# Attention, experts and last sums in one piece of program, and an earlier load of the last block's x rows

## The diff under test

The pieces `attend_and_route`, `experts` and `add_up` become one: the experts and the last sums are methods of a class `Experts`, called at the end of each engine's program, and each engine goes on when its own waits are met. SyncE waits for the total counts, the base stores and all scatters before the first slot load, since the experts' buffers lie where buffers of the attention lie. Of the last sums, SyncE loads `acc0` when all adds to `acc0` have landed, and ScalarE loads `acc1` when all adds to `acc1` have. `sum_in` lies where the weights lie, so SyncE also waits for the last output of TensorE. The x rows of the last block go into the half of `attended` that the block before has left, instead of `x_tile`, and GpSimd issues their load when the experts of the block before have been chosen, ahead of its counts.

```diff
@@ build
+        with ExitStack() as before_weights:
+            sum_in = sb(before_weights, "sum_in", [P, NB, NACC, TB, D])
         weights = sb(kernel_scope, "weights", [P, W_KEPT, W_ROW])
@@
+            with ExitStack() as buffers:
+                later = Experts(nc, buffers, kernel_scope, sb, sem, w_packed, w_in, slots_d, acc_d, out, pair, ring,
+                                ident, weights, sum_in)
             with ExitStack() as scope:
                 attend_and_route(nc, scope, sb, sem, x, w_out, e_bias, q_rows_d, k_rows_d, c_masks, c_diagonal, c_eye, c_before,
                                  c_tri, c_slot, c_ids, c_spare, qk_d, v_d, slots_d, acc_d,
-                                 pair, ring, mix, ident, g_t, sg_t, su_t, sd_t, keys, probs, queries, weights, w_in, w_packed)
-        with ExitStack() as scope:
-            experts(nc, scope, sb, sem, w_packed, w_in, slots_d, acc_d, pair, ring, ident, weights)
-        with ExitStack() as scope:
-            add_up(nc, scope, sb, sem, acc_d, out)
+                                 pair, ring, mix, ident, g_t, sg_t, su_t, sd_t, keys, probs, queries, weights, w_in, w_packed, later)
@@ attend_and_route, sync
             for e in range(W_KEPT):
                 sp.dma_start(weights[:, e], w_packed[e]).then_inc(w_in[e], 16)
+            sp.wait_ge(total_done, TB * NB)
+            sp.wait_ge(base_out, 16 * (NB - 1))
+            sp.wait_ge(last_base_out, 16)
+            sp.wait_ge(scattered, 16 * TB * TOPK * NB)
+            later.sync(sp)
@@ tensor
+            later.tensor(pe)
@@ scalar
             act.dma_start(tile_rows(acc_d[0][0:T, :], NB - 1), base[:]).then_inc(last_base_out, 16)
-            act.wait_ge(last_base_out, 16)
+            later.scalar(act)
@@ gpsimd
+            def load_last_x():
+
+                for n in range(2):
+                    taken_by_act(pool, (NB - 2, "heads", n))
+                pool.dma_start(attended[:, NB % 2], tile_rows(x, NB - 1)).then_inc(x_tile_in, 16)
+
@@
                 pool.wait_ge(chosen_done, b + 1)
+                if b == NB - 2:
+                    load_last_x()
                 if b:
...
                 scatter(b, 0)
-                if b < NB - 1:
+                if b < NB - 2:
                     load_x(b + 1)
                 scatter(b, 1)
@@
             pool.wait_ge(scattered, 16 * TB * TOPK * NB)
+            later.gpsimd(pool)
@@ vector, route
-                        nc.vector.tensor_tensor(x2[:, two, :], x2[:, two, :], x_tile[:, two, :],
+                        nc.vector.tensor_tensor(x2[:, two, :], x2[:, two, :], attended[:, NB % 2, two, :],
                                                 ALU.add).then_inc(x_added, 1)
@@
                 route(tick, NB - 1)
+            later.vector(dve)
```

More of the change, by code:

```diff
@@ L604, in attend_and_route @@
                      c_slot, c_ids, c_spare, qk_d, v_d, slots_d, acc_d, pair, ring, mix, ident, g_t, sg_t, su_t, sd_t,
-                     keys, probs, queries, weights, w_in, w_packed):
+                     keys, probs, queries, weights, w_in, w_packed, later):
     masks = sb(scope, "masks", [P, 2, P], BF16)
@@ L1516, in _ @@
                 route(tick, NB - 1)
[L1519 to L1537, removed]
-        return 16 * CC * (e // NACC)
[L1541 to L1563, removed]
-                for c in range(DC):
[L1565 to L1645, removed]
-                    copy_slots(e + 2)
-                if e + 1 < E:
-                    activate(e + 1)
-        @block.gpsimd
-        def _(pool):
-            for e in range(E):
-                a = e % NACC
-                if e >= NACC:
-                    pool.wait_ge(added[a], added_before(e))
-                for s in range(CC):
-                    pool.wait_ge(weighted, CC * e + s + 1)
-                    nc.gpsimd.indirect_dma_start(
-                        acc_d[a], bass.IndirectOffsetOnAxis(ap=slot_n[:, e % LOADS, s, ID_COL:ID_COL + 1].bitcast(I32), axis=0),
-                        ye[:, e % 4, s, :], None, bounds_check=T + CAP - 1, oob_is_err=True,
-                        compute_op=ALU.add).then_inc(added[a], 16)
-            for a in range(NACC):
-                pool.wait_ge(added[a], 16 * CC * E // NACC)
@@ L1666, in add_up @@
-def add_up(nc, scope, sb, sem, acc_d, out):
-    parts = sb(scope, "sum_in", [P, NB, NACC, TB, D])
-    came = [sem(scope, f"came{b}") for b in range(NB)]
-    summed = sem(scope, "summed")
-    left = sem(scope, "left")
-    accs = [a[0:T, :].rearrange("(b p n) d -> b p n d", p=P, n=TB) for a in acc_d]
-    outs = out.rearrange("(b p n) d -> b p n d", p=P, n=TB)
-    with nc.Block() as block:
-        @block.sync
-        def _(sp):
-            for b in range(NB):
-                sp.dma_start(parts[:, b, 0], accs[0][b]).then_inc(came[b], 16)
-            for b in range(NB):
-                sp.wait_ge(summed, b + 1)
-                sp.dma_start(outs[b], parts[:, b, 0]).then_inc(left, 16)
-            sp.wait_ge(left, 16 * NB)
-        @block.scalar
-        def _(act):
-            for b in range(NB):
-                act.dma_start(parts[:, b, 1], accs[1][b]).then_inc(came[b], 16)
-        @block.vector
-        def _(dve):
-            for b in range(NB):
-                dve.wait_ge(came[b], 16 * NACC)
-                nc.vector.tensor_tensor(parts[:, b, 0], parts[:, b, 0], parts[:, b, 1], ALU.add).then_inc(summed, 1)
+            later.vector(dve)
@@ new lines, with __init__, added_before, tensor @@
+class Experts:
+    def __init__(self, nc, buffers, kernel_scope, sb, sem, w_packed, w_in, slots_d, acc_d, out, pair, ring, ident,
+                 weights, sum_in):
+        self.nc, self.w_packed, self.w_in, self.slots_d, self.acc_d = nc, w_packed, w_in, slots_d, acc_d
+        self.pair, self.ring, self.ident, self.weights, self.sum_in = pair, ring, ident, weights, sum_in
+        self.slot_n = sb(buffers, "slot_n", [P, LOADS, CC, PAY])
+        self.slot_t = sb(buffers, "slot_t", [P, 2, DC, CAP])
+        self.silu = sb(buffers, "xsilu", [P, 2, CAP])
+        self.hid = sb(buffers, "xhid", [P, 2, CAP])
+        self.ye = sb(buffers, "ye", [P, 4, CC, D])
+        self.slots_in = [sem(kernel_scope, f"slots_in{n}") for n in range(LOADS)]
+        self.turned = sem(kernel_scope, "xturned")
+        self.slot_copied = sem(kernel_scope, "slot_copied")
+        self.hid_ready = sem(kernel_scope, "hid_ready")
+        self.gated = sem(kernel_scope, "xgated")
+        self.acted = sem(kernel_scope, "acted")
+        self.out_ready = sem(kernel_scope, "out_ready")
+        self.weighted = sem(kernel_scope, "weighted")
+        self.added = [sem(kernel_scope, f"added{n}") for n in range(NACC)]
+        self.came = [sem(kernel_scope, f"came{b}") for b in range(NB)]
+        self.summed = sem(kernel_scope, "summed")
+        self.left = sem(kernel_scope, "left")
+        self.accs = [a[0:T, :].rearrange("(b p n) d -> b p n d", p=P, n=TB) for a in acc_d]
+        self.outs = out.rearrange("(b p n) d -> b p n d", p=P, n=TB)
+    def added_before(self, e):
+        return 16 * CC * (e // NACC)
+    def sync(self, sp):
+        slot_n, slots_in, weights, w_in = self.slot_n, self.slots_in, self.weights, self.w_in
+        slot_rows = self.slots_d.rearrange("(e p c) w -> e p c w", c=CC, p=P)
+        for e in range(LOADS):
+            sp.dma_start(slot_n[:, e], slot_rows[e]).then_inc(slots_in[e], 16)
+        for e in range(E):
+            if e + LOADS < E:
+                sp.wait_ge(self.turned, e + 1)
+                sp.wait_ge(self.weighted, CC * (e + 1))
+                sp.wait_ge(self.added[e % NACC], self.added_before(e) + 16 * CC)
+                sp.dma_start(slot_n[:, e % LOADS], slot_rows[e + LOADS]).then_inc(slots_in[e % LOADS], 16)
+            if e + W_KEPT < E:
+                sp.wait_ge(self.out_ready, e + 1)
+                sp.dma_start(weights[:, e % W_KEPT], self.w_packed[e + W_KEPT]).then_inc(w_in[e % W_KEPT], 16)
+        sp.wait_ge(self.out_ready, E)
+        sp.wait_ge(self.added[0], 16 * CC * E // NACC)
+        for b in range(NB):
+            sp.dma_start(self.sum_in[:, b, 0], self.accs[0][b]).then_inc(self.came[b], 16)
+        for b in range(NB):
+            sp.wait_ge(self.summed, b + 1)
+            sp.dma_start(self.outs[b], self.sum_in[:, b, 0]).then_inc(self.left, 16)
+        sp.wait_ge(self.left, 16 * NB)
+    def tensor(self, pe):
+        nc, pair, ring, weights, slot_n, slot_t, hid = (self.nc, self.pair, self.ring, self.weights, self.slot_n,
+                                                        self.slot_t, self.hid)
+        def turn(e):
+            pe.wait_ge(self.slots_in[e % LOADS], 16 * (e // LOADS + 1))
+            if e >= 2:
+                pe.wait_ge(self.slot_copied, e - 1)
+            for c in range(DC):
+                for s in range(CC):
+                    last = nc.tensor.transpose(pair[e % 2][:, 0, c * CAP + s * P:c * CAP + (s + 1) * P],
```

(95 more changed lines are left out.)

## The computation

```python
# attention: 16 heads of 16, causal, ALiBi bias
q, k, v = split(layernorm(x) @ W_qkv)
attn = softmax(q @ k.T / sqrt(16) + alibi_causal_bias)
x = x + (attn @ v) @ W_out

# experts: E = 64, K = 8 of them per token, CAP = 256 places per expert
h = layernorm(x)
topk_idx, topk_w = route(h)           # sigmoid scores, 8 groups, 4 groups kept, top 8
xe[e, place] = h[token]               # the first 256 tokens of each expert, the rest dropped
ye = (silu(xe @ w1.T) * (xe @ w3.T)) @ w2.T
out = segment_sum(ye * topk_w, token)
x = x + out + shared_expert(h)        # shared expert: silu(h @ g.T) * (h @ u.T) @ d.T
```

## The kernel as it stood

| | us |
|---|---|
| median of three runs (lowest, highest) | 2353.66 (2341.85, 2357.69) |
| profiled execution, its own time | 2346.77 |
| its span | 2345.0 |
| busy in the span: PE, DVE, ACT, POOL | 2066.5, 1693.4, 1314.0, 600.8 |
| last `x2` halves of the last block leave ScalarE (L1130) | 1939.49, 1941.21 |
| first scatter of the last block issued | 1979.11 |
| first slot load of the experts issued | 2027.01 |
| first expert's add issued, last one's end | 2039.95, 2308.00 |
| last sums, from the first load to the end of the span | 2311.92 to 2345.0 |
| median landing time of an expert's add (issue to landing) | 4.7 |
| DMA in 2320 to 2345 us: share, rate | 0.98, 398 GB/s |
| DMA in 1940 to 1980 us: share, rate | 0.76, 277 GB/s |
| DMA in 2010 to 2024 us: share, rate | 0.03, 5 GB/s |

### One profiled run, no edit

One profiled execution on the slowest core, in us unless ns is written; L12 is line 12 of the kernel. 1 busy time (PEld: TensorE's weight loads), 2 busy tenths in 40 slices (PEclk: granted clock), 3 DMA queues, 4 the chain that ended last, 5 costly groups with the idle time before them and its releaser, 6 DMA issues. The chain is left out here.

```text
span 2345.0 us, 43472 instructions
## 1 busy us (share of the span) xinstructions
PE 2066.5 (88%) x16414; PEld 1027.0 (44%) x16414; DVE 1693.4 (72%) x3908; ACT 1314.0 (56%) x1640; POOL 600.8 (26%) x587
## 2 busy tenths in 40 slices
PE   6958999999999999999999999999999984387780
PEld 4513344334444444444444444444445553365660
DVE  3578999998999878978888888878877754122221
ACT  2202777877777777766767676666665641122230
POOL 2400111112000023000330023005023346566773
PEclk9955999999999999989999999999999987699995
DMA  6853344445222234222322233223232106299987
GB/s 211 319 120 94 124 143 136 133 145 164 71 60 68 71 98 120 67 55 70 100 74 65 56 98 79 55 76 89 62 93 49 49 19 234 73 221 217 178 152 244
DMA packets 212911, 266.89 MB, mean 114 GB/s; under 512 B 38147, under 2 KB 135085, under 8 KB 212689
## 3 DMA queue, kind: packets, MB, share of 16 engines
q1 hardware_dynamic: 171584, 200.36, 29.8%
q0 software_dynamic: 39440, 59.06, 10.8%
q10 hardware_dynamic: 1680, 4.72, 0.5%
HBM read 177.19 MB, written 119.72 MB: 127 GB/s over the span
## 5 line engine op out<-in xcount | busy, mean ns | idle before, releaser
L1099 ACT ACTIVATE probs<-pair 128x1024 f32<-128x1024 f32 (+3 forms) x1152 | 1094.8, 955 | 309.7 <-PE pair L918 227.2
L1260 DVE TENSOR_REDUCE maxima<-ring 128x1 f32<-128x512 f32 x1680 | 1061.8, 683 | 144.1 <-PE ring L895 140.7
L934 PE MATMUL mix<-probs,vals 128*32 128x256 f32 (+3 forms) x8192 | 675.0, 401 | 0.6 <-ACT probs L1099 0.4
L895 PE MATMUL ring<-keys,queries 50*128 50x512 f32 (+3 forms) x2176 | 646.5, 481 | 29.2 <-DVE maxima L1260 15.0
L918 PE MATMUL pair<-queries,keys 58*128 58x512 f32 (+3 forms) x2304 | 558.9, 409 | 7.5 <-ACT gate_up L1140 4.0
L895 PEld LDWEIGHTS ring<-keys,queries 50*128 50x128 f32 x2176 | 264.7, 186 | 514.6 <-DVE maxima L1260 310.8
L1251 DVE CUSTOM_DVE_ANT_0 ring<-ring,diagonal 128x512 f32<-128x512 f32 x496 | 234.4, 513 | 97.8 <-PE ring L895 96.5
L934 PEld LDWEIGHTS mix<-probs,vals 128*32 128x32 f32 x8192 | 163.0, 108 | 309.5 <-issue 207.4
L1210 POOL DMA_INDIRECT slots<-rows,index x256 | 250.9, 980 | 163.1 <-DVE index L1463 88.1
L918 PEld LDWEIGHTS pair<-queries,keys 58*128 58x128 f32 x2304 | 259.4, 188 | 58.8 <-issue 34.0
L1658 POOL DMA_INDIRECT acc<-ye,slot_n x128 | 197.2, 1541 | 90.8 <-ACT ye L1616 65.1
(11 more groups left out here) (154 smaller groups left out, 1573.2 us busy)
## 6 DMA issues: line engine op xcount, KB each, us to landing
keys<-qk_parts SPq DMA_DIRECT2D x864, 64.0 KB
vals<-v_padded SPq DMA_DIRECT2D x144, 256.0 KB, 2.9
weights<-in_experts SPq DMA_DIRECT2D x64, 384.0 KB, 6.7
slots<-empty POOLq DMA_DIRECT2D x64, 324.0 KB, 2.8
slot_n<-slots SPq DMA_DIRECT2D x64, 324.0 KB, 3.6
qk_parts<-parts SPq DMA_DIRECT2D x32, 512.0 KB, 2.8
queries<-qk_parts SPq DMA_DIRECT2D x192, 64.0 KB
v_padded<-vpad SPq DMA_DIRECT2D x8, 1024.0 KB, 5.0
```

What stands on the lines that cost most here:

```text
L895: return nc.tensor.matmul(into[:, 0:QB - hidden], queries[rows, u % QUERIES_KEPT, l, n * P:(n + 1) * P], keys[rows, (chunks_before[u] + r) ...
L934: last = nc.tensor.matmul(mix[VW * j:VW * (j + 1), first:end], vals[:, at, k % TB, VW * j:VW * (j + 1)], probs[:, i % PROBS, j, first:end] ...
L1099: nc.scalar.activation(probs[:, i % PROBS, 2 * l:2 * l + 2, 0:n], pair_of(("scores", u, i, l))[:, :, 0:n], ACT.Exp).then_inc(pair_taken, 1)
L1260: nc.vector.tensor_reduce(maxima[:, n, j:j + 1, r], tile_bank(v, t)[:, 0:QB - hidden], AX.X, ALU.max).then_inc(tiles_maxed, 1)
```

## On the chip

Faster: a run takes 0.56% less time than it did.

| | before | after |
|---|---|---|
| median us (lowest, highest), 20 runs each | 2346.92 (2341.85, 2374.51) | 2336.86 (2321.92, 2353.21) |
| ratio, 95% interval | | 0.9944 [0.9918, 0.9970] |
| profiled execution, its own time | 2346.77 | 2321.92 |
| its span | 2345.0 | 2320.1 |

The change makes the kernel 0.6% faster, 13 us by the ratio, with an interval from 7 to 19 us; the two medians lie 10.1 us apart. The profiled execution of the changed kernel is the fastest of its 20 runs, so the 24.9 us between the two spans are not the effect of the change; it has to be read stage by stage.

A forecast was written before the change was run, and what follows sets the result against it. GpSimd's scatters, 1.28 us apart, were to bound the last block's route, DMA at 398 GB/s the last sums. Gains of 4.6, 4.2 and 4.7 us sum to 13.5: 2353.7 - 13.5 = 2340 us, 8 times in 10 between 2328 and 2352.

The forecast's parts named there:

- The x rows: Last block's route: early x brings the index chain 6.8 us forward, the previous block's scatters limit this; gain 4.6 us.
- The border: Between last scatter's issue and first slot load: of 7.0 us, landing needs 2 to 3; gain 4.2 us.
- The last sums: After the experts: `acc0` loads start near 2306.5 instead of 2311.9, `acc1` loads about 1.7 us earlier; gain 4.7 us.
- The strongest counter-case: Experts and last sums: early `acc0` loads slow the last adds to 12.4 us, DMA-bound rounds stretch; about 2362 us.

## Afterwards

### Why the prediction was right

The kernel became faster by 13 us (ratio 0.9944, interval 7 to 19 us), where 13.5 us were forecast, and the main cause is that three waits between stages went away: for the last block's x rows (5.1 us), at the border between attention and experts (5.8 us) and ahead of the last sums (3.3 us). The largest was a drain of GpSimd, an instruction that each engine runs as it leaves a piece of the program: at the border behind the attention, all engines waited for one drain of 5.4 us. In the trace of the kernel before it is the first of these rows; the second is GpSimd's drain at the border ahead of the last sums (views of the two borders' lines):

```profile
L784 POOLq DRAIN  x1: 5381/5381/5381, 2021.4 to 2021.4; - x1
...
L1541 POOLq DRAIN  x1: 1190/1190/1190, 2310.5 to 2310.5; - x1
```

The drains of the four other engines at the first of these borders began at 1994.1 or before, and the longest took 3.6 us.

The three parts, each with what was said and what was measured:

- **The x rows, said 4.6 us, measured 5.1.** The forecast had the last adds end at 1941.9, and the gain then cut from 6.8 us to 4.6 by the wait for the scatters of the block before. In the changed kernel's profiled execution the adds ended at 1943.83, as the matmuls ahead of them took 5.15 us at a granted clock of 0.75 and not 3.69 us at 1.00, and no such wait is seen; with the early load alone, at full clock, the indices did wait 1.21 us for those scatters. Both ended alike: the last scatter's issue ended 82.0 us behind the weights' issue, in all eight kernels with the early load within 0.2 us, against 87.4 and 86.9 in the two without. So the limit was rightly named as GpSimd's stream of scatters, but little of it is a wait for landing: of the 85.0 us from the first of the last two blocks' 64 scatters to the end of the last one, 81.9 are their issue at 1.28 us each. Kernels whose last block began 0.6 us sooner lost that again in its 32 scatters (41.2 against 40.6 us); why is not shown.
- **The border, said 4.2 us, measured 5.8.** This term was mis-sized. The forecast gave landing 2 to 3 us of the 7.0 and took the rest for the crossing. Landing needs 1.2 us. The crossing is the drain: 5.4 us at this border, 1.2 us at the one ahead of the last sums, so that the 3.9 us of that one said nothing about this one. An empty second border put behind this one cost 0.4 us, and with all joined a drain alone, which the slot loads had to wait for, took 5.5 of the 5.8 us back; where nobody waited for it, it took none. The trace of before had held it, as the rows above show. Nor is the drain paid for later: the changed kernel has its only one behind the attention at its very end, and it takes 1.2 us.
- **The last sums, said 4.7 us, measured 3.3.** The `acc0` loads started 5.3 us earlier against the last add, as forecast with 5.4. The step that failed is that the loads of `acc1` would start 1.7 us earlier as well: they started 2.7 us later than before, since the last add landed 8.1 us after its issue among the early loads, and 3.9 us in the kernel in which the loads of both accumulators wait for all adds. With both waiting, the last sums took 35.6 us, with the early loads 33.7 on average (32.9 to 34.3), before 37.0: 1.4 us for the border, 2.0 us for an early start of 3.8 us. The DMA engines moved 329 GB/s among the last adds and 395 behind them; over those 6.6 us that is, as an estimate, 1.1 of the missing 1.8 us.

The parts sum to 14.2 us, a ratio of 0.9940. That this is so near the forecast 13.5 us is partly luck: the border was forecast 1.6 us too low and the last sums 1.4 us too high, and the two cancel. So is the time itself: 2340 us was reckoned from a median of three runs, 2353.7 us, while twenty runs of the kernel before have 2346.92; less 13.5 that is 2333.4 us, 3.4 us below the measured median. Runs of single parts agree: early x alone 0.9972 [0.9943, 1.0001], an interval that just reaches no change, for an expected 0.9978, the joining alone 0.9957 [0.9938, 0.9976] for 0.9961, and the whole with one early start undone 0.9946 [0.9927, 0.9965] for 0.9948.

What did not happen: the two profiled executions are 24.9 us apart, and 9.3 of that is in the experts' rounds, which the forecast left alone. It was right to. In five joined programs the rounds took 258.8 to 267.6 us, in five with the border 263.7 to 268.1, and the longest of the joined ones is above four of the others. The means differ by 2.4 us, with spreads of 8.8 and 4.3; a difference of that size can't be ruled out or shown by these runs. The strongest counter-case had two halves. That the early loads would slow the last adds did happen (from 3.9 to 8.1 us), but the DMA engines were at a share of 1.01 meanwhile, so only part of the early start was lost. That the earlier experts' rounds would stretch is not seen.

The forecast range was set by the noise, and the runs show where that lies: the issue of the weights, ahead of which the change moves nothing but one load, stood at 1932.6 us before, at 1933.1 after, and at up to 1962.1 us in the eight other traces. The windows of the slowest of them, the changed kernel with last sums that wait for both accumulators, show a granted clock below full speed in the midst of the attention, where the kernel before has 1.00 from 1200 to 1600 us (after the stretch and its length: busy us of PE, PEld, DVE, ACT and POOL, then the granted clock, DMA share and GB/s):

```profile
1200.00:1400.00 200.00, 195.62 (x1726) 87.02 (x1722) 168.83 (x418) 139.33 (x160) 18.09 (x22) 1.00 0.27 71
1400.00:1600.00 200.00, 195.97 (x1538) 88.20 (x1538) 152.72 (x377) 122.15 (x146) 28.53 (x31) 0.89 0.25 66
1600.00:1750.00 150.00, 145.75 (x1149) 68.25 (x1149) 111.90 (x315) 89.76 (x112) 35.16 (x37) 0.89 0.26 70
```

### What to carry to other kernels

A border between two pieces of a program costs what its last engine needs to leave, and here that was GpSimd's drain behind its indirect DMAs, 5.4 us at one border and 1.2 us at the other: look under the border's line for the drains of the queues before pricing it, and do not price one border by another. Where the next stage needs only that transfers have landed, wait for their semaphore and let the drain, if one is wanted, run beside the next stage. When two profiled executions differ by more than the medians, cut the spans at marks that both have, and take for the change only what stays the same in several kernels.

### What the runs showed of the hardware that was not expected

- A drain of GpSimd after its scatters took 5378 to 5381 ns in six kernels, at the border or without one, with all scatters landed before; behind the experts' adds it took 1189 to 1216 ns, at the border behind the first piece, in which GpSimd issues no indirect DMA, 1367 to 1374 ns, and right behind another drain 40 ns. What it does in the 5.4 us, and why the adds leave less of it, stays open.
- GpSimd's queue runs ahead of its work: a drain stood open 15.3 us before GpSimd had issued its last scatter, with 12 scatters still to start.
- The last block's last scatter, in a stretch in which the DMA engines move 5 GB/s, lands within 1.2 us of the end of its issue; an accumulating add landed 3.9 us behind the start of its issue, and in the seven kernels with 4 MB of loads beside it 7.8 to 9.2 us behind it.
